# Three of sixteen expert pairs of the last layer spread by TensorE products, where GpSimd scattered all sixteen

## The chip, the cores and the metric

The kernel runs on one core of a Trainium2 chip. The metric is the time of one execution on the device in microseconds (us), the median of several. A core has TensorE (PE, with its weight loads shown as PEld), VectorE (DVE), ScalarE (ACT), GpSimd (POOL) and SyncE (SP), each with its own instruction queue; they meet at semaphores. DMAs are issued by SP and by POOL and carried out by 16 DMA engines.

## The reference

The model has four layers, each a cross attention and a feed forward, on x of 4 x 256 tokens by 256 features (T = 1024 tokens, D = 256). Only the last feed forward is touched, a mixture of 32 experts (beside 32 idle ones that compute nothing):

```python
logits = xf @ w_cls.T                       # 1024 x 64
scores = softmax(logits); topk_idx = top_k(scores + bias, 8)
w = scores at topk_idx, normalised, * 1.5   # w_r of real experts, w_z of idle ones
buf[e, pos] = xf[token]                     # up to CAP = 128 tokens for each expert
gu = buf @ w_gate_up[e]; act = silu(g) * u  # 256 -> 2 x 128
y = act @ w_down[e]                         # 128 -> 256
out = sum over the chosen experts of w_r * y[e, pos], * (1 + sum w_z)
x = x + tanh(g_ffn[3]) * out
```

## The kernel before

Each expert takes a block of P = 128 slots, each holding a token's row number or a spare row past the 1024 real ones. After the router, `slot_row[:, e]` holds these numbers for expert e. `rows3` in DRAM holds each token's normalised row (256 floats) with its 32 weights (tanh of the gate included) behind it. Two tensors in DRAM, `sums3[0]` and `sums3[1]`, are the sums: the first begins as x, the second as zeros; even experts add into the first, odd ones into the second.

The loop goes over 16 pairs of experts (pair i is experts 2i and 2i+1). For each pair:

- GpSimd gathers the 128 rows of each expert into `xg` (8 buffers, `XSLOTS`) with an indirect DMA (line 2792).
- TensorE turns them by four transposes (line 2853, into `gT_ps`, two PSUM banks), ScalarE copies the result to `xgT` (line 2902), TensorE makes gate and up (line 2864, 8 products of 128 x 128 x 128 in float32, each shown as two matmul records), ScalarE and VectorE make silu(g) * u (lines 2908, 3003, 3007), and TensorE makes the down product (line 2872, two products of 128 x 128 x 256, four records, into `dn3_ps`, two PSUM banks).
- VectorE's `rows_out` multiplies by the weight (line 2998) into `y3`, which has `YSLOTS` = 4 buffers: expert e waits until the scatter of expert e - 4 has landed.
- GpSimd adds the 128 rows of each expert into `sums3[e % 2]` by an indirect DMA with an add (line 2800, the scatter). Scatter e waits for y3 of e, and for the scatter of e - 2, which adds to the same tensor, to land.

GpSimd's queue is written out by hand: gathers 0 to 7, then for each e the scatter of e and the gather of e + 8. TensorE's is: transposes of pairs 0 and 1, gate and up of pair 0, then for each i gate and up of i + 1, down of i, transposes of i + 2. After the loop SP waits for all 32 scatters, loads both sums back in `OUT_PARTS` = 4 parts (8 DMAs of 256 KB, line 2783), VectorE adds the two for each part (line 3020), and SP stores each part of the output.

## Time and profile before

| what | us |
|---|---|
| median of 3 runs | 1023.79 |
| lowest and highest of them | 1021.54, 1033.04 |
| the profiled execution's own time | 1029.15 |
| span of the profiled execution | 1027.3 |
| busy in the span: PE, DVE, ACT, POOL | 789.0, 621.6, 412.8, 314.8 |
| first gather of the last expert loop, from the span's start | 900.86 |
| first and last scatter of it, start | 914.98, 1008.93 |

The profiled execution is one run of its own, so steps are summed against its span of 1027.3 us and then carried to the median. Times in rows of the trace are microseconds from the span's start. The mean granted TensorE clock over the span is 0.877 of full speed.

### The profile page before, as it was taken

The numbers are of one execution on the slowest core, as the hardware profiler recorded it, in microseconds if no ns is written. First come the engines' busy times: TensorE is split into PE (matmuls) and PEld (weight loads), VectorE is DVE, ScalarE is ACT, GpSimd is POOL, SyncE is SP. The second block draws the span as 40 slices with busy tenths as digits, with TensorE's granted clock in tenths as the row PEclk, the third lists the DMA queues.
The fourth block names the chain that finished last, engine by engine and source line by source line (L and its number), as shares of the span: only waits on it lengthen the run. The fifth ranks groups of instructions, "written<-read, shape, count | busy, mean of one in ns | idle before, by whom it ended". The sixth has DMA issues, their size and how long they took to land.

```text
span 1027.3 us, 15358 instructions
## 1 busy us (share of the span) xinstructions
PE 789.0 (77%) x5378; PEld 544.8 (53%) x5378; DVE 621.6 (61%) x1692; ACT 412.8 (40%) x984; POOL 314.8 (31%) x375
## 2 busy tenths in 40 slices
PE   7897899998899829776789999998875563266660
PEld 5576456566788729663445555555442232255550
DVE  2554566674787664335658789787865876732221
ACT  1342233331122202221478778988874542121110
POOL 1410100001232106435414336052221232068872
PEclk9898899999899859997989999999995665579885
DMA  9400000000000065984200000000008500135546
GB/s 331 148 1 0 1 1 1 0 1 1 1 1 1 32 218 181 298 264 144 66 1 10 4 2 12 2 2 2 2 1 352 196 1 41 42 77 88 88 77 148
DMA packets 30857, 72.87 MB, mean 71 GB/s; under 512 B 6806, under 2 KB 17751, under 8 KB 29404
## 3 DMA queue, kind: packets, MB, share of 16 engines
q1 hardware_dynamic: 22332, 56.67, 15.7%
q0 software_dynamic: 8448, 15.21, 7.8%
q8 instruction: 44, 0.72, 0.3%
q14 instruction: 33, 0.27, 0.1%
HBM read 57.69 MB, written 14.17 MB: 70 GB/s over the span
## 4 chain that ended last, share of the span: by engine, by line
PE 57%; DVE 21%; issue 8%; ACT 8%; DMA 4%; POOL 2%; SPq 1%; DVEq 0%; POOLq 0%; ACTq 0%
PE psum L1883 5%; PE psum L712 4%; PE psum L2864 4%; PE psum L1835 3%; PE psum L1901 3%; PE psum L1384 3%; PE psum L1861 3%; PE psum L743 3%; PE psum L1121 2%; ACT attn_region L1992 2%; DVE attn_region L2069 2%; DMA l_sums<-ffn_region,scratch 2%; PE psum L1061 2%; PE psum L362 2%; PE psum L1393 1%
## 5 line engine op out<-in xcount | busy, mean ns | idle before, releaser
L1992 ACT ACTIVATE attn_region<-attn_region 128x256 f32<-128x256 f32 x256 | 126.6, 499 | 5.8 <-DVE attn_region L2074 5.2
L2069 DVE CUSTOM_DVE_ANT_0 attn_region<-psum,attn_region 128x256 f32<-128x256 f32 x256 | 93.1, 419 | 36.1 <-PE psum L1861 32.1
L1883 PE MATMUL psum<-ident,attn_region 128*128 128x128 f32 x640 | 107.2, 292 | 10.1 <-ACT scratch L2005 8.8
L1883 PEld LDWEIGHTS psum<-ident,attn_region 128*128 128x128 f32 x640 | 69.3, 144 | 62.6 <-issue 46.5
L201 POOL TENSOR_TENSOR ln_rstd<-ln_mv,minus_half 128x2 f32<-128x2 f32 x20 | 14.2, 712 | 235.2 <-DVE ln_mv L185 216.3
L2005 ACT ACTIVATE scratch<-psum 128x512 f32<-128x512 f32 x120 | 69.6, 587 | 21.4 <-PE psum L1883 21.2
L712 PE MATMUL psum<-ffn_region,xT 128*128 128x512 f32 x128 | 62.8, 630 | 0.0
L1783 POOL TENSOR_TENSOR scratch<-attn_region 128x512 f32<-128x512 f32 x16 | 20.4, 1273 | 131.3 <-ACT attn_region L1995 130.1
L2800 POOL DMA_INDIRECT l_sums<-ffn_region,scratch x32 | 50.6, 1580 | 18.0 <-DVE ffn_region L2998 8.8
L1901 PE MATMUL psum<-scratch,attn_region 128*32 128x128 f32 x1024 | 55.2, 288 | 0.9 <-ACT scratch L2011 0.9
L2998 DVE TENSOR_SCALAR ffn_region<-psum,scratch 128x256 f32<-128x256 f32 x32 | 14.7, 482 | 64.9 <-PE psum L2872 58.3
L1992 ACT ACTIVATION_READ_ACCUMULATOR attn_region<-attn_region 128x1 f32 x256 | 49.0, 191 | 0.0
L2864 PE MATMUL psum<-scratch,attn_region 128*128 128x128 f32 x256 | 39.0, 317 | 9.8 <-ACT scratch L2902 7.6
L1477 POOL DMA_INDIRECT scratch<-l_rows,scratch x32 | 30.5, 953 | 45.4 <-DVE scratch L1610 22.9
L1020 POOL TENSOR_TENSOR scratch<-scratch 128x256 f32<-128x256 f32 x32 | 25.8, 812 | 59.0 <-DVE scratch L1209 58.4
L2792 POOL DMA_INDIRECT scratch<-l_rows,scratch x32 | 31.6, 987 | 38.5 <-DMA l_rows<-scratch 29.0
L2864 PEld LDWEIGHTS psum<-scratch,attn_region 128*128 128x128 f32 x256 | 36.0, 225 | 13.1 <-ACT scratch L2902 10.3
L1861 PE MATMUL psum<-attn_region 32*128 32x512 f32 x256 | 37.8, 660 | 5.8 <-DVE attn_region L2074 4.1
L1384 PE MATMUL psum<-scratch,ffn_region 128*128 128x128 f32 x256 | 32.0, 278 | 12.9 <-issue 12.9
L712 PEld LDWEIGHTS psum<-ffn_region,xT 128*128 128x128 f32 x128 | 24.4, 201 | 26.0 <-issue 25.5
L1384 PEld LDWEIGHTS psum<-scratch,ffn_region 128*128 128x128 f32 x256 | 29.8, 192 | 15.3 <-issue 15.3
L1434 DVE SCALAR_TENSOR_TENSOR scratch<-scratch,psum 128x256 f32<-128x256 f32 x20 | 8.4, 421 | 46.9 <-ACT scratch L1421 46.9
(396 smaller groups left out, 1836.3 us busy)
## 6 DMA issues: line engine op xcount, KB each, us to landing
ffn_region<-in_f_experts_dram SPq DMA_DIRECT2D x33, 384.0 KB, 5.1
attn_region<-in_f_experts_dram SPq DMA_DIRECT2D x4, 3072.0 KB, 20.4
l_expert_rows<-prob SPq DMA_DIRECT2D x16, 256.0 KB, 4.5
ffn_region<-in_f_w_dram SPq DMA_DIRECT2D x1, 2048.0 KB, 11.0
attn_region<-in_l_wo_dram SPq DMA_DIRECT2D x1, 2048.0 KB, 19.6
attn_region<-in_l_w_dram SPq DMA_DIRECT2D x1, 1536.0 KB, 6.5
ffn_region<-in_f_gate_dram SPq DMA_DIRECT2D x1, 1408.0 KB, 6.8
attn_region<-in_l_w_dram SPq DMA_DIRECT2D x4, 256.0 KB, 4.7
```

The costliest lines, as they stand in the source:

```text
L712: ins = pe.matmul(ps[:, n * BANK:(n + 1) * BANK], xT[:, c, j * P:(j + 1) * P], f0_w[:, w, c, n * BANK:(n + 1) * BANK], start=(c == 0), sto ...
L743: ins = pe.matmul(y0_ps, hidT[:, g, :], f0_down[:, g, :], start=(g == 0), stop=(g == I0 // P - 1))
L1384: ins = pe.matmul(gu3_ps[i % 2][:, k, a, :], weights(i, k)[:, at:at + P], xgT[:, i % 2, k, c, :], start=(c == 0), stop=(c == C - 1))
L1861: ins = pe.matmul(l2_sc[g], l2_qT[rows, b % 2, c, j * P:(j + 1) * P], l2_kdiag[rows, c, 2 * half:2 * half + 2, :].rearrange("p a k -> p (a ...
L1883: ins = pe.transpose(l2_pt_ps[n % 2][:, t * P:(t + 1) * P], probs[:, t, g * P:(g + 1) * P], ident[:, :])
L1901: ins = pe.matmul(l2_o_ps[rows, 0, c, :], l2_vwide[:, b % 2, at:at + W], turned, start=(h == 0 and e == 0), stop=(h == HQ - 1 and e == 1))
L1992: ins = act.activation(ps, ps, ACT.Exp, bias=l2_neg[:, u % 2, r, g:g + 1], accum_out=l2_sum[:, j, h:h + 1])
L2005: act.activation(flat(l2_probT[:, n % NQ, :, :]), l2_pt_ps[n % 2], ACT.Copy).then_inc(s_pt, 1)
L2069: st.mark(dve.tensor_tensor_reduce(out=l2_prob[:, u % 2, g, r * S:(r + 1) * S], in0=l2_sc[g][:, r * S:(r + 1) * S], in1=l2_mask[:, b % 2, ...
L2792: pool.indirect_dma_start(xg[:, e % XSLOTS, :], None, rows3[:, :], bass.IndirectOffsetOnAxis(ap=slot_row[:, e:e + 1], axis=0))\
L2800: pool.indirect_dma_start(sums3[e % 2][:, :], bass.IndirectOffsetOnAxis(ap=slot_row[:, e:e + 1], axis=0), y3[:, e % YSLOTS, :], None, comp ...
L2864: ins = pe.matmul(gu3_ps[i % 2][:, k, a, :], f3_w[:, 2 * i + k, at:at + P], xgT[:, i % 2, k, c, :], start=(c == 0), stop=(c == C - 1))
```

## The change

Pairs 5, 10 and 15 (`SPREAD3`) are no longer scattered. Their weighted rows go to a buffer of their own (`spread_y`), and TensorE puts them in their tokens' places: VectorE makes for each of the two experts a matrix of marks, 128 slots by 1024 token rows, which is 1 where the slot's row number equals the name of the row (`row_names`, a new input of 512 KB loaded by SP), and TensorE multiplies the marks with the weighted rows, eight products of 128 x 128 x 256 for each expert, into four PSUM banks that stay open as sums over the three pairs. The banks are cleared first by a product with zeros each. In TensorE's queue the 12 steps (four products each) stand behind the transposes of the following loops: pair 5 in loops 6 to 9, pair 10 in loops 11 to 14, pair 15 after the loop. At the end VectorE adds the PSUM sums to x, part by part, after the two sums from DRAM.

To free four banks, the transposes' and the down product's PSUM go from two banks to one each, with the waits that this asks for. The remaining 13 pairs (`ADDED3`) use `y3` and the two sums in DRAM as before, counted by their place among the 13. The rest is one more VectorE instruction for each half of the slots, `slot_at_row`, which is `slot_row` in float32.

```diff
+        SPREAD3 = (5, 10, 15)
+        ADDED3 = [i for i in range(PAIRS3) if i not in SPREAD3]
+        row_names = ffn_region.take([P, T])
+        row_marks = ffn_region.take([P, 2, T])
+        spread_y = ffn_region.take([P, 2, D])
+        y_of = lambda e: spread_y[:, e % 2, :] if e // 2 in SPREAD3 else y3[:, 2 * (ADDED3.index(e // 2) % 2) + e % 2, :]
...
+        gT3_ps = bank(1).rearrange("p (e c s) -> p e c s", e=2, c=C)
+        down3_ps = bank(5).rearrange("p (e d) -> p e d", e=2)
+        spread_ps = [bank(n) for n in (0, 2, 6, 7)]
...
+            sp.dma_start(row_names, A["f3_row_names"]).then_inc(s_f3_load, 16)
...
-                sp.wait_ge(s_sum3[k], 16 * (E3 // 2))
+                sp.wait_ge(s_sum3[k], 16 * len(ADDED3))
...
             def scatter(e):
+                n = ADDED3.index(e // 2)
                 pool.wait_ge(s_y3, 2 * FIRST3 + e + 1)
-                if e >= 2:
-                    pool.wait_ge(s_sum3[e % 2], 16 * (e // 2))
+                if n:
+                    pool.wait_ge(s_sum3[e % 2], 16 * n)
...
             for e in range(E3):
-                scatter(e)
+                if e // 2 in ADDED3:
+                    scatter(e)
...
             def turn_rows(i):
-                pe.wait_ge(s_gT_out, TURNED3 + i - 1)
+                pe.wait_ge(s_gT_out, TURNED3 + i)
...
             def down(i):
                 pe.wait_ge(s_hid3, FIRST3 + i + 1)
-                pe.wait_ge(s_y3, 2 * (FIRST3 + i - 1))
+                pe.wait_ge(s_y3, 2 * (FIRST3 + i))
...
+            def spread_rows(n, k, half):
+                pe.wait_ge(s_row_marks, n + 1)
+                pe.wait_ge(s_y3, 2 * (FIRST3 + SPREAD3[n] + 1))
+                for t in range(half * NT // 2, (half + 1) * NT // 2):
+                    ins = pe.matmul(spread_ps[t // 2][:, t % 2 * D:(t % 2 + 1) * D], row_marks[:, k, t * P:(t + 1) * P],
+                                    spread_y[:, k, :], start=False,
+                                    stop=(n == len(SPREAD3) - 1 and k == 1 and t % 2 == 1))
+                ins.then_inc(s_spread, 1)
+
+            def clear(a):
+                pe.matmul(spread_ps[a], ident[:, :], zeros[:, 0:BANK], start=True, stop=False)
+
+            steps = [(n, k, half) for n in range(len(SPREAD3)) for half in range(2) for k in range(2)]
+            first_step = {i + 1 + s: 4 * n + s for n, i in enumerate(SPREAD3) for s in range(4)}
...
                 if i + 2 < PAIRS3:
                     turn_rows(i + 2)
+                if i < len(spread_ps):
+                    clear(i)
+                if i in first_step:
+                    spread_rows(*steps[first_step[i]])
+            for step in steps[-4:]:
+                spread_rows(*step)
...
             def rows_out(i):
+                if i in SPREAD3:
+                    dve.wait_ge(s_spread, 4 * SPREAD3.index(i))
                 for k in range(2):
                     e = 2 * i + k
-                    if e >= YSLOTS:
-                        dve.wait_ge(s_sum3[e % 2], 16 * (e // 2 - YSLOTS // 2 + 1))
+                    if i in ADDED3[2:]:
+                        dve.wait_ge(s_sum3[k], 16 * (ADDED3.index(i) - 1))
...
+            def rows_marked(i):
+                n = SPREAD3.index(i)
+                dve.wait_ge(s_spread, 4 * n)
+                for k in range(2):
+                    ins = dve.tensor_scalar(row_marks[:, k, :], row_names, slot_at_row[:, 2 * i + k:2 * i + k + 1], None, ALU.is_equal)
+                ins.then_inc(s_row_marks, 1)
...
                 if i + 1 < PAIRS3:
                     hidden(i + 1)
+                if i + 1 in SPREAD3:
+                    rows_marked(i + 1)
...
-                dve.tensor_tensor(x[:, part, :], x[:, part, :], others[:, part, :], ALU.add).then_inc(s_res, NT // OUT_PARTS)
+                st.done(dve.tensor_tensor(x[:, part, :], x[:, part, :], others[:, part, :], ALU.add))
+                dve.wait_ge(s_spread, 4 * len(SPREAD3) - 2 + 2 * (h * 2 // OUT_PARTS))
+                dve.tensor_tensor(x[:, part, :].rearrange("p t d -> p (t d)"), x[:, part, :].rearrange("p t d -> p (t d)"),
+                                  spread_ps[h], ALU.add).then_inc(s_res, NT // OUT_PARTS)
```

## Rows read from the trace of the kernel before

**Rows 1.** Windows of the last loop: length, busy time by engine, granted clock, DMA share, GB/s

```profile
915.00:925.00 10.00, 7.45 (x53) 6.43 (x54) 4.09 (x11) 2.21 (x5) 8.17 (x7) 1.00 0.44 69
...
955.00:965.00 10.00, 8.29 (x42) 7.38 (x43) 2.05 (x6) 1.58 (x3) 7.96 (x7) 0.66 0.51 84
...
993.00:1013.00 20.00, 4.67 (x28) 3.56 (x28) 4.08 (x10) 0.98 (x2) 11.05 (x8) 0.75 0.47 53
```

**Rows 2.** GpSimd's instructions in order of time: start, length, line, idle before

```profile
946.93 1.59 POOL L2800 DMA_INDIRECT l_sums<-ffn_region,scratch  x1 [0.30 <-DVE ffn_region L2998]
948.82 0.99 POOL L2792 DMA_INDIRECT scratch<-l_rows,scratch  x1 [0.30 <-issue]
950.12 1.59 POOL L2800 DMA_INDIRECT l_sums<-ffn_region,scratch  x1 [0.30 <-issue]
...
990.30 1.00 POOL L2792 DMA_INDIRECT scratch<-l_rows,scratch  x1 [0.30 <-issue]
991.60 1.59 POOL L2800 DMA_INDIRECT l_sums<-ffn_region,scratch  x1 [0.30 <-issue]
993.49 1.56 POOL L2800 DMA_INDIRECT l_sums<-ffn_region,scratch  x1 [0.30 <-DVE ffn_region L2998]
996.20 1.55 POOL L2800 DMA_INDIRECT l_sums<-ffn_region,scratch  x1 [1.15 <-DMA l_sums<-ffn_region,scratch]
999.51 1.55 POOL L2800 DMA_INDIRECT l_sums<-ffn_region,scratch  x1 [1.76 <-DVE ffn_region L2998]
```

**Rows 3.** Chain that ended last, in order of time: start, length, what

```profile
937.11 2.05 PE psum L2864 x16
939.16 0.87 PE psum L2872 x4
940.03 2.15 issue
942.18 0.64 PE psum L2853 x4
...
942.85 0.61 ACT scratch L2902
...
957.11 3.79 PE psum L2864 x16
...
993.49 5.29 DMA l_sums<-ffn_region,scratch
...
1004.44 3.75 DMA l_sums<-ffn_region,scratch
...
1008.93 3.77 DMA l_sums<-ffn_region,scratch
...
1015.98 7.96 DMA ffn_region<-l_sums
...
1024.03 0.69 DVE x L3020
```

**Rows 4.** VectorE's instructions in order of time, last loop and end

```profile
984.75 0.48 DVE L2998 TENSOR_SCALAR ffn_region<-psum,scratch 128x256 f32<-128x256 f32 x1 [3.14 <-PE psum L2872]
...
997.53 0.48 DVE L2998 TENSOR_SCALAR ffn_region<-psum,scratch 128x256 f32<-128x256 f32 x1 [3.09 <-PE psum L2872]
...
1016.86 0.69 DVE L3020 TENSOR_TENSOR x<-x,ffn_region 128x512 f32<-128x512 f32 x1 [12.64 <-DMA ffn_region<-l_sums]
```

**Rows 5.** GpSimd in order of time, the earlier expert stage

```profile
481.17 1.16 POOL L1493 DMA_INDIRECT ffn_region<-l_expert_rows,scratch  x1 [0.30 <-issue]
482.64 0.95 POOL L1493 DMA_INDIRECT ffn_region<-l_expert_rows,scratch  x1 [0.30 <-issue]
```

**Rows 6.** VectorE in order of time, the same stretch

```profile
481.43 0.73 DVE L195 TENSOR_SCALAR xn<-x,ln_mv,ln_rstd 128x256 f32<-128x256 f32 x2
```

**Rows 7.** Instructions of line 2312: shortest, median, longest in ns

```profile
L2312 DVE TENSOR_SCALAR ffn_region<-ffn_region x2: 952/1284/1616, 575.0 to 669.1; 128x2816 f32<-128x2816 f32 x1, 128x1536 f32<-128x1536 f32 x1
```

**Rows 8.** Costliest groups by form, VectorE, line 2080

```profile
L2080 DVE TENSOR_TENSOR attn_region<-psum,attn_region 128x1024 f32<-128x1024 f32 x16 | 19.6, 1224 | 0.6
```

More of the change, by code:

```diff
@@ L158, in flamingo @@
         s_const = sem("const_set")
-        s_gates = sem("gates_set")
         s_dve = sem("vector_step")
@@ L2719, in flamingo @@
         slot_row = scratch.take([P, E3], mybir.dt.uint32)
+        slot_at_row = scratch.take([P, E3])
         spread_at = scratch.take([P, HALF3, LO3])
@@ L2749, in flamingo @@
         s_sum3 = [sem(f"expert_rows_added_{k}") for k in range(2)]
+        s_row_marks = sem("rows_of_pair_marked")
+        s_spread = sem("expert_rows_spread_by_products")
         place_ps = bank(7)[:, 0:NT * E3]
@@ L2796, in scatter @@
             def scatter(e):
+                n = ADDED3.index(e // 2)
                 pool.wait_ge(s_y3, 2 * FIRST3 + e + 1)
-                if e >= 2:
-                    pool.wait_ge(s_sum3[e % 2], 16 * (e // 2))
+                if n:
+                    pool.wait_ge(s_sum3[e % 2], 16 * n)
                 pool.indirect_dma_start(sums3[e % 2][:, :], bass.IndirectOffsetOnAxis(ap=slot_row[:, e:e + 1], axis=0),
-                                        y3[:, e % YSLOTS, :], None, compute_op=ALU.add).then_inc(s_sum3[e % 2], 16)
+                                        y_of(e), None, compute_op=ALU.add).then_inc(s_sum3[e % 2], 16)
             pool.wait_ge(s_f3_dve, ROWS_A)
@@ L2869, in down @@
                 pe.wait_ge(s_hid3, FIRST3 + i + 1)
-                pe.wait_ge(s_y3, 2 * (FIRST3 + i - 1))
+                pe.wait_ge(s_y3, 2 * (FIRST3 + i))
                 for k in range(2):
-                    ins = pe.matmul(dn3_ps[i % 2][:, k, :], hid3[:, i % 2, k, :], f3_w[:, 2 * i + k, 2 * D:3 * D],
+                    ins = pe.matmul(down3_ps[:, k, :], hid3[:, i % 2, k, :], f3_w[:, 2 * i + k, 2 * D:3 * D],
                                     start=True, stop=True)
                 ins.then_inc(s_dn3, 1)
+            def spread_rows(n, k, half):
[10 more added lines that the diff above has]
+            first_step = {i + 1 + s: 4 * n + s for n, i in enumerate(SPREAD3) for s in range(4)}
             turn_rows(0)
@@ L2973, in rows_of @@
                                          in1=found_in[:, 0, half3(h)], op0=ALU.mult, op1=ALU.add).then_inc(s_f3_dve, 1)
+                st.done(dve.scalar_tensor_tensor(out=slot_at_row[:, half3(h)], in0=slot_ps[h], scalar=float(NT),
+                                                 in1=found_in[:, 0, half3(h)], op0=ALU.mult, op1=ALU.add))
             marks(0)
@@ L2993, in rows_out @@
             def rows_out(i):
+                if i in SPREAD3:
+                    dve.wait_ge(s_spread, 4 * SPREAD3.index(i))
                 for k in range(2):
                     e = 2 * i + k
-                    if e >= YSLOTS:
-                        dve.wait_ge(s_sum3[e % 2], 16 * (e // 2 - YSLOTS // 2 + 1))
-                    dve.tensor_scalar(y3[:, e % YSLOTS, :], dn3_ps[i % 2][:, k, :], xg[:, e % XSLOTS, D + e:D + e + 1], None,
+                    if i in ADDED3[2:]:
+                        dve.wait_ge(s_sum3[k], 16 * (ADDED3.index(i) - 1))
+                    dve.tensor_scalar(y_of(e), down3_ps[:, k, :], xg[:, e % XSLOTS, D + e:D + e + 1], None,
                                       ALU.mult).then_inc(s_y3, 1)
+            def rows_marked(i):
[4 more added lines that the diff above has]
+                ins.then_inc(s_row_marks, 1)
             def hidden(i):
@@ L3008, in hidden @@
                                          in1=gu3_ps[i % 2][:, :, 1, :], op0=ALU.mult, op1=ALU.mult).then_inc(s_hid3, 1)
+            dve.wait_ge(s_f3_load, 16 * 5)
             hidden(0)
@@ L3168, in laid_out @@
     a["f3_bias"] = rows(inp["L3_ffn_bias"])
+    a["f3_row_names"] = rows(np.arange(T, dtype=f).reshape(P, NT).T)
     a["upto"] = np.triu(np.ones((P, P), f))
```

4 lines of the change are left out of this document (2 added, 2 removed).

## The prediction, made before the changed kernel ran

> **What bounds the kernel now.** The change touches only the last expert loop and what follows it, 127 us of a span of 1027.3 us. I read first the windows of that loop: TensorE is busy 7.45 us of 10 near its beginning, GpSimd 8.17 [rows 1]. The next view is GpSimd's own timeline. A scatter takes 1.59 us, the gap behind it 0.30, a gather 0.99, a gap again: from the scatter of expert 10 to that of expert 11 are 3.19 us [rows 2], 6.38 for a pair. From the scatter of expert 0 (914.98) to that of expert 25 no gap is over 0.31 us; the first and last of these scatters are in the table ahead and in [rows 2]. So GpSimd's queue sets the pace.
>
> The chain of waits goes through TensorE all the same, and this is where a reader can go wrong. It shows, for each pair, 2.05 us of gate and up, 0.87 of down, 2.15 called "issue", 0.64 of transposes and 0.61 of ScalarE's copy [rows 3]. The 2.15 us that wait for nothing the profile names stand ahead of the transposes, whose input is a gather: they are TensorE waiting for a transfer that GpSimd issued late. TensorE needs 4.2 us of the 6.38.
>
> After the last gather (990.30) a second pattern begins. The scatter of expert e waits for that of e - 2 to land. Expert 25's starts at 993.49 and takes 5.29 us to land, 27's starts at 999.51, 29's at 1004.44 and lands 3.75 later, 31's at 1008.93 and lands 3.77 later, at 1012.70 [rows 2, 3]. Then come SP's eight loads, the last of which lands 7.96 us after its issue, and VectorE's last addition of 0.69 us at 1024.03 [rows 3].
>
> **The scatters removed.** Each takes 1.59 + 0.30 = 1.89 us out of GpSimd's queue [rows 2].
>
> - Pairs 5 and 10: four scatters, 7.56 us. Expert 25's scatter then starts at 993.49 - 7.56 = 985.93.
> - Pair 15: after expert 25 the odd chain has steps to 27, 29 and 31. Without 31 it ends when 29 has landed, 1004.44 + 3.75 = 1008.19 in today's times, in place of 1012.70: 4.51 us [rows 3]. The even chain is a step shorter too.
>
> Together 12.07 us, if nothing else becomes late.
>
> **TensorE's new work.** A step of spread_rows is four products of 128 x 128 x 256. Two such products, the down step, take 0.87 us [rows 3], so a step is 1.74. It stands behind the transposes, while ScalarE copies for 0.61 us, so 0.65 of it costs nothing. A loop with a step takes 0.64 + 1.74 + 2.05 + 0.87 = 5.30 us against the 6.38 of the GpSimd queue; it fits. The four clearing products have 512 columns each, as many as one down step, 0.87 us each; two of them lengthen a loop by 0.2 us at the beginning, when VectorE's rows are needed by GpSimd only several us later, and I count nothing.
>
> Is the weighted row there when the earlier scatter wants it? Expert 24's is made at 984.75 + 0.48 = 985.23 [rows 4], and its scatter would start at 991.60 - 7.56 = 984.04. So TensorE must come forward too. It can: the gathers that it waits for in pair 13 (the only ones ahead of down 12) are issued behind one removed pair, 3.78 us sooner, and the step costs 1.74 - 0.65 = 1.09 on that path. 985.23 - 3.78 + 1.09 = 982.5, some 1.5 us in time. Expert 28's is made at 998.01 today [rows 4]; with both removed pairs ahead of pair 15's gathers, and TensorE then running at its own 5.30 us per loop, I get about 993, against a scatter of expert 29 at about 996.9 (985.93 + 5.29 + 0.73 + 4.20 + 0.73, the spacing of today's chain).
>
> **One buffer in place of two.** The transposes wait for ScalarE's copy of the pair before, which gate and up of that pair has waited for already: nothing. Down i waits for VectorE's rows of pair i - 1. In VectorE's queue these stand at most 1 us behind down i - 1, except when they wait for a buffer of y3; the gather that TensorE awaits ahead of its next down is issued later than the scatter that frees this buffer. Nothing in the loop; in the tail down 15 waits for expert 25's scatter to land (985.93 + 5.29 = 991.2), which is before hid3 of pair 15 is ready (about 994).
>
> **VectorE's marks.** Two comparisons of 128 x 1024 for each spread pair. None like it is in the trace. Line 2312, one input, 128 x 1536 and 128 x 2816, takes 952 and 1616 ns [rows 7], 0.52 ns for each column more, so 0.69 us; an addition of 128 x 1024 takes 1.22 [rows 8]. I take 0.69, for a comparison with one input is nearer to line 2312. They stand between hidden and rows_out, where VectorE idles 3.1 us for TensorE [rows 4]: hidden. The wait for s_spread ahead of pair 10's marks is for a step that TensorE has then just done, and behind it are 2.92 us of gate, up and down.
>
> But the marks run beside GpSimd's queue, which is the bound. In the earlier expert stage a gather takes 1.16 us with two VectorE scalings of 128 x 256 from SBUF to SBUF (0.73 us together) inside it, and 0.95 in the next undisturbed one [rows 5, 6]: 0.21 lost for 0.73. For 1.38 us of marks that makes 0.40, for pairs 5 and 10 0.80 us. Pair 15's fall where GpSimd waits for landings. The bounds are 0 and the full length, 4 x 1.22 = 4.9 us.
>
> The Trainium skill ("SBUF — State Buffer", section "Who interferes with whom") speaks against this change here: it says that a VectorE instruction in a two-port mode and GpSimd exclude each other on a shared pair of ports for the whole instruction, and that a DMA issued by GpSimd then cannot get its descriptors written. The trace agrees that there is such a cost, 0.21 us, but not its full 0.73 [rows 5, 6]; by the page the sum would lose the whole length of the marks, which is the second rival's case.
>
> **The end.** Each of the four parts gets a second addition, from PSUM, of 128 x 512. Line 2080 reads PSUM too, at 1.22 us for twice the columns [rows 8], and line 3020 takes 0.69 [rows 4]: 0.69, and 0.04 for the step between them. Only the last part's is on the path, 0.73 us. Pair 15's products: down 15 done at about 995.2, its rows at 996.6 with the marks ahead of them, four steps to 1003.6; the clock was 0.75 in this stretch [rows 1], and at half speed they would end at 1010.5. They are needed at 1016.86 - 12.07 + 0.69 = 1005.5 (the first two) and, with the four parts' additions evenly spread from 1016.86 to 1024.03, at about 1010 (the last two) [rows 3, 4]. Cover is there; at half speed it is used up to the last half microsecond.
>
> SP's load of row_names, 512 KB, goes out two DMAs ahead of the store that the first gather waits for, on a queue that idles until VectorE has the weights: no cost. slot_at_row is two instructions of about 0.2 us, the first on a side path that TensorE passes while it waits for gathers: no cost.
>
> **The sum.** -7.56 - 4.51 + 0.73 + 0.80 = -10.54 us. Against the profiled execution: span 1016.8, own time 1018.6. The profiled execution lies 5.4 us above the median of 1023.79, which is rest of the kernel and not this loop, so I take the difference over: 1013.3 us.
>
> **Rivals.**
>
> 1. TensorE falls behind in places. At the half clock gate and up take 3.79 us in place of 2.05 [rows 3], and in one window the mean clock was 0.66 [rows 1]. A loop with a step that falls wholly into such a stretch takes some 10 us, 3.6 more than GpSimd's pair, against a reserve of 1.5 us at expert 24. One such stretch at a bad place costs 2 us, two 4 to 5. For it: today's loop has such stretches, and the table's first scatter to its last is 94 us, long enough for several. Against it: TensorE is busier, hence fewer waits ahead of which it slows. 1015 to 1018 us.
> 2. The marks stop GpSimd for their whole length. Four times 0.69 us in place of the 0.80 counted, 2 us worse, or 4.1 worse at 1.22: 1015.3 to 1017.4 us. The row against it is the 0.21 of [rows 5].
> 3. Slower: TensorE becomes the bound of the loop. At 5.30 us for a loop at full clock it would need more than 6.38 + 12.07/9 = 7.7 us in each of the nine loops from 6 to 14, that is a mean granted clock under 0.69 all through. At a clock of 0.6 a loop takes 8.8 us, nine loops 79.5 against 57.4, 22 more less 12: 1034 us. Only single windows show such a clock today [rows 1].
> 4. The tail isn't shortened, because pair 15's products are late: with marks, rows and four steps at half clock and TensorE 3 us behind, VectorE's last additions begin at 1014 to 1015, and 3 us of the gain are lost: 1016 us.
>
> **Chances and range.** The forecast (1011 to 1015.5) 0.55; rival 1 0.16; rival 2 0.10; rival 3 0.07; rival 4 0.05; a gain over 12 us, if landings come sooner with fewer transfers, 0.07. Range 1009 to 1020: it takes in rivals 1, 2 and 4 and the bound of the marks, and leaves out rival 3 and the far end of a gain that doesn't appear. A change of 1% is 10.2 us, about what a measurement here tells from none. The forecast lies just on the edge: somewhat over half of its 0.55, and the larger gains, are faster by over 1%, 0.43 in all; within 1% 0.49; slower 0.08.
>
> **What would show it.** GpSimd's timeline: behind the gather of expert 17 two gathers in a row without a scatter, again for 10; gaps of 0.30 us all through up to expert 25's scatter, which starts near 986.7; a gap ahead of a scatter that names VectorE's rows would be rival 1, a gather or scatter of 1.7 us or more beside the marks rival 2. The last scatter lands near 1001.5, VectorE's last addition ends 0.73 later than the landings alone ask. The 12 steps show up as products of 1.74 us with a clock over 0.85. The prediction is wrong if TensorE is busy without a break between pairs 8 and 14 and GpSimd waits for it.

## The result, and the profile after

The changed kernel takes 1019.08 us in the median of 18 runs (1010.60 to 1024.26), the kernel before 1029.62 in the median of 18 (1019.99 to 1034.97). The ratio is 0.9914, with a 95% interval of 0.9887 to 0.9942: 0.9% faster, clear of noise, 6 to 12 us. A second measurement gave 0.9879 (0.9807 to 0.9951), a third 0.9869 (0.9826 to 0.9913). Ratios leave out runs that took over 1.5% longer than the fastest of the same kernel, the slow ones: none in these three measurements, three of ten with pair 15 alone, one of four with pairs 3, 7, 11 and 15, one of 25 of the kernel before in the measurement with the first four experiments.

The page of the profiled execution (span, busy time and share, the granted clock in 40 slices) shows GpSimd 8.8 us less busy and TensorE 19.7 us more:

```profile
span 1016.2 us, 15580 instructions
...
PE 808.7 (80%) x5482; PEld 561.9 (55%) x5482; DVE 628.3 (62%) x1704; ACT 413.1 (41%) x984; POOL 306.0 (30%) x369
...
PEclk9799899999899968998879999999997666559898
```

GpSimd's instructions in order of time, changed kernel:

```profile
916.79 1.63 POOL L2813 DMA_INDIRECT l_sums<-ffn_region,scratch  x1 [4.31 <-DVE ffn_region L3037]
...
936.00 1.59 POOL L2813 DMA_INDIRECT l_sums<-ffn_region,scratch  x1 [0.30 <-issue]
937.90 1.44 POOL L2804 DMA_INDIRECT scratch<-l_rows,scratch  x1 [0.30 <-issue]
...
947.91 0.99 POOL L2804 DMA_INDIRECT scratch<-l_rows,scratch  x1 [0.30 <-issue]
949.20 0.95 POOL L2804 DMA_INDIRECT scratch<-l_rows,scratch  x1 [0.30 <-issue]
950.46 0.95 POOL L2804 DMA_INDIRECT scratch<-l_rows,scratch  x1 [0.30 <-issue]
951.71 1.62 POOL L2813 DMA_INDIRECT l_sums<-ffn_region,scratch  x1 [0.30 <-issue]
...
967.68 1.72 POOL L2813 DMA_INDIRECT l_sums<-ffn_region,scratch  x1 [0.30 <-issue]
969.71 1.14 POOL L2804 DMA_INDIRECT scratch<-l_rows,scratch  x1 [0.31 <-issue]
...
986.46 1.59 POOL L2813 DMA_INDIRECT l_sums<-ffn_region,scratch  x1 [0.30 <-issue]
988.35 1.56 POOL L2813 DMA_INDIRECT l_sums<-ffn_region,scratch  x1 [0.30 <-issue]
...
993.29 1.55 POOL L2813 DMA_INDIRECT l_sums<-ffn_region,scratch  x1 [0.78 <-DMA l_sums<-ffn_region,scratch]
...
998.07 1.56 POOL L2813 DMA_INDIRECT l_sums<-ffn_region,scratch  x1 [0.86 <-DVE ffn_region L3037]
```

These answer to [rows 2]. Scatters and gathers have their old lengths and gaps of 0.30 us. From 947.91 three gathers follow each other: pair 5's two scatters are gone. The 1.44 beside 0.99 at 937.90, and 1.72 and 1.14 at 967.68 and 969.71, stand beside the marks; the kernels that make no marks in the loop have no such long ones. Expert 25's scatter starts at 988.35, 71.56 us after the first; before it was 993.49 - 914.98 = 78.51. Experts 26 to 29 follow (29 at 998.07), and the first load back goes 10.7 us earlier (1002.02 for 1012.76), though the loop began 1.8 us later.

VectorE's instructions in order of time (line 3044 the marks, 3037 the weighted rows, 3069 and 3071 the two additions):

```profile
937.72 1.41 DVE L3044 TENSOR_SCALAR ffn_region<-ffn_region,scratch 128x1024 f32<-128x1024 f32 x2
...
984.23 0.87 DVE L3037 TENSOR_SCALAR ffn_region<-psum,scratch 128x256 f32<-128x256 f32 x2 [3.91 <-PE psum L2886]
...
993.86 0.88 DVE L3037 TENSOR_SCALAR ffn_region<-psum,scratch 128x256 f32<-128x256 f32 x2 [3.15 <-PE psum L2886]
...
995.59 1.54 DVE L3044 TENSOR_SCALAR ffn_region<-ffn_region,scratch 128x1024 f32<-128x1024 f32 x2
...
1005.79 0.69 DVE L3069 TENSOR_TENSOR x<-x,ffn_region 128x512 f32<-128x512 f32 x1 [7.89 <-DMA ffn_region<-l_sums]
...
1012.06 0.69 DVE L3069 TENSOR_TENSOR x<-x,ffn_region 128x512 f32<-128x512 f32 x1
1012.84 0.69 DVE L3071 TENSOR_TENSOR x<-x,psum 128x512 f32<-128x512 f32 x1
```

Marks take 0.75 us each (two in 1.41, for the second starts before the first has ended). Expert 24's row, made at 984.23 + 0.48, is there 1.75 us ahead of its scatter at 986.46; expert 29's is ready at 994.74, its scatter starts at 998.07 (the gap of 0.86 ahead of it names VectorE's rows, which had long been made: it was the landing of expert 27's scatter). The fourth part's first addition starts right behind the third part's second, with no wait for a load named: at the end it is VectorE's own additions that follow each other.

The chain of waits shows a loop with a step, and it answers to [rows 3]:

```profile
959.82 0.87 PE psum L2886 x4
960.69 0.44 PE psum L2867 x4
961.12 1.73 PE psum L2894 x8
962.85 1.78 PE psum L2878 x16
964.64 0.87 PE psum L2886 x4
...
974.16 3.60 PE psum L2878 x16
```

Down, transposes, step, gate and up, with nothing between them: 959.82 to 964.64, 4.82 us. The transposes take 0.44 and gate and up 1.78, where [rows 3] has 0.64 and 2.05; here no wait stands ahead of either. One gate and up (974.16) still runs at half speed, 3.60 us; no gap in GpSimd's queue followed. Pair 15's products, and six windows (columns as in [rows 1]):

```profile
998.05 7.14 PE L2894 MATMUL psum<-ffn_region 128*128 128x256 f32 x32 [1.34 <-DVE ffn_region L3037]
```

```profile
915.00:925.00 10.00, 9.10 (x59) 7.07 (x58) 4.14 (x11) 2.35 (x5) 6.81 (x5) 1.00 0.34 56
...
935.00:945.00 10.00, 6.30 (x31) 4.71 (x29) 4.46 (x10) 1.08 (x3) 8.17 (x7) 0.83 0.49 83
945.00:955.00 10.00, 8.78 (x50) 7.69 (x50) 1.82 (x5) 1.58 (x3) 7.87 (x8) 0.83 0.55 98
955.00:965.00 10.00, 10.00 (x68) 9.23 (x67) 3.24 (x8) 2.29 (x5) 8.17 (x7) 1.00 0.56 90
...
985.00:995.00 10.00, 10.00 (x66) 9.23 (x65) 3.62 (x10) 1.63 (x4) 7.24 (x5) 1.00 0.54 69
995.00:1005.00 10.00, 8.63 (x39) 6.82 (x37) 2.80 (x6) 0.00 (x0) 3.20 (x2) 1.00 0.53 89
```

The products end at 1005.19, at full clock. The first addition from PSUM, at 1006.58, needs only the first two of pair 15's four steps, done at about 1001.6; the last two are needed by the third part's, at 1011.40. So they are 5 and 6 us in time. TensorE is busy all through 955 to 965, at a clock of 1.00 where the kernel before had 0.66 in the like-numbered window [rows 1]; in 935 to 955, ahead of pair 5's first steps for the most part, the changed kernel has 0.83 where the kernel before had 1.00.

A look at single executions needs a stretch that leaves out what varies ahead of the loop. I take it from the start of the first scatter to the end of VectorE's last addition, in three pieces: to the last gather (GpSimd's queue), from there to SP's first load back (the scatter chain), and from there to the end (loads and additions). All numbers are us from each kernel's own trace.

| kernel | first gather at | to last gather | to loads | to end | stretch |
|---|---|---|---|---|---|
| before | 900.86 | 75.32 | 22.46 | 11.96 | 109.74 |
| before, second profile | 901.61 | 75.30 | 20.98 | 10.70 | 106.98 |
| after | 902.43 | 68.37 | 16.86 | 11.51 | 96.74 |
| after, second profile | 908.23 | 68.40 | 16.28 | 11.14 | 95.82 |
| after, third profile | 907.27 | 68.11 | 16.45 | 11.47 | 96.03 |
| scatters kept, products of zeros | 892.88 | 75.64 | 21.38 | 11.45 | 108.47 |
| scatters left out, no products | 900.59 | 68.09 | 16.31 | 11.21 | 95.61 |
| the same, two buffers | 901.50 | 68.24 | 16.40 | 11.22 | 95.86 |
| only pair 15 | 900.23 | 75.28 | 16.95 | 11.40 | 103.63 |
| only pairs 5 and 10 | 904.38 | 68.49 | 20.84 | 11.58 | 100.91 |
| marks twice | 898.85 | 69.00 | 16.23 | 11.17 | 96.40 |
| pairs 3, 7, 11, 15 | 894.70 | 65.15 | 16.70 | 11.51 | 93.36 |
| the same, PSUM sum first | 904.34 | 64.45 | 16.85 | 10.75 | 92.05 |
| products twice in the loop | 906.53 | 72.29 | 20.02 | 10.65 | 102.96 |

### The profile page after: what moved, and what is told of

Its sections match the earlier page's. It is cut to its first block, busy times and chain, and to the rows that moved or that the text cites. A ratio compares the mean times of both kernels' runs of the same rounds, so it can differ in the third digit from the quotient of the medians.

```text
span 1016.2 us, 15580 instructions
## 1 busy us (share of the span) xinstructions
PE 808.7 (80%) x5482; PEld 561.9 (55%) x5482; DVE 628.3 (62%) x1704; ACT 413.1 (41%) x984; POOL 306.0 (30%) x369
## 4 chain that ended last, share of the span: by engine, by line
PE 57%; DVE 21%; issue 8%; ACT 7%; DMA 4%; POOL 2%; SPq 1%; DVEq 0%; POOLq 0%; ACTq 0%
PE psum L1882 6%; PE psum L711 4%; PE psum L1834 3%; PE psum L2878 3%; PE psum L1900 3%; PE psum L1860 3%; PE psum L742 3%; PE psum L1383 2%; PE psum L1120 2%; ACT attn_region L1991 2%; DVE attn_region L2068 2%; PE psum L361 2%; PE psum L1060 2%; DMA ffn_region<-in_f_experts_dram 2%; PE psum L295 1%
## 5 line engine op out<-in xcount | busy, mean ns | idle before, releaser
L2813 POOL DMA_INDIRECT l_sums<-ffn_region,scratch x26 | 41.5, 1595 | 14.1 <-issue 6.1
L1860 PE MATMUL psum<-attn_region 32*128 32x512 f32 x256 | 37.8, 661 | 5.9 <-DVE attn_region L2073 4.1
L2878 PE MATMUL psum<-scratch,attn_region 128*128 128x128 f32 x256 | 36.1, 302 | 2.1 <-ACT scratch L2937 1.4
```

What stands on the lines that cost most here:

```text
L1860: ins = pe.matmul(l2_sc[g], l2_qT[rows, b % 2, c, j * P:(j + 1) * P], l2_kdiag[rows, c, 2 * half:2 * half + 2, :].rearrange("p a k -> p (a ...
L2813: pool.indirect_dma_start(sums3[e % 2][:, :], bass.IndirectOffsetOnAxis(ap=slot_row[:, e:e + 1], axis=0), y_of(e), None, compute_op=ALU.ad ...
L2878: ins = pe.matmul(gu3_ps[i % 2][:, k, a, :], f3_w[:, 2 * i + k, at:at + P], xgT[:, i % 2, k, c, :], start=(c == 0), stop=(c == C - 1))
```

## The experiments

**Two profiles again: is 13 us in the stretch luck?** The kernels are unchanged.

> The kernel before, unchanged, for a second profile. The question is how much of the distance between two profiles lies ahead of the changed loop: the first gather starts at 900.9 us before the change, 902.4 after it, and at 892.9, 900.6, 900.2 and 904.4 in the four experiments, which have the same code up to there. Theory, this is variation of single executions: the first gather falls anywhere between 890 and 906, while the stretch from the first scatter to the last addition repeats within 1 us of 109.7. Rival, the stretch itself varies by several us with TensorE's clock, and 109.7 was a long one: 107 or less.

> The changed kernel, unchanged, for a second profile. Theory: the stretch from the first scatter to the last addition is 96.7 us again within 1 us, and the first gather lies anywhere between 890 and 906. Rival: the 13 us that the stretch gained in the first pair of profiles were luck, and it is 100 here, which would explain why the medians differ by 8.9 us.

> The changed kernel once more, unchanged. Two profiles each give 109.7 and 107.0 us for the stretch from the first scatter to the last addition before the change and 96.7 and 95.8 after it, 12.1 us between the means, while the whole kernel's ratio of 0.9914 with its interval of 0.9887 to 0.9942 stands for 8.9 us, 6.0 to 11.6. Theory, the stretch is the whole difference and the rest is spread of single executions ahead of it: the stretch is 96 us a third time and the ratio falls near 0.988. Rival, something of the change costs 3 us ahead of the loop in most executions: the ratio stays at 0.991 or above though the stretch is 96.

Measured: the kernel before against itself 0.9995 (0.9965 to 1.0025). The stretch is 106.98 us the second time, 2.8 less than the first, so the limit of 1 us that I set was too tight, the rival's bound of 107 was just met, and part of the 13 us was luck: the first piece repeats within 0.02, the other two vary by over a us each, with how soon DMAs land (expert 27's scatter starts 6.02 and 4.43 us behind expert 25's, and the last of the eight loads lands 11.18 and 9.92 us after the first is issued). TensorE's clock, which the rival named, isn't needed for it. After the change it is 96.74, 95.82, 96.03. Means 108.36 and 96.20: 12.2 us gained, 7.0 in GpSimd's queue (75.31 to 68.29), 5.2 in the scatter chain (21.72 to 16.53), nothing in the rest (11.33 to 11.37). That is 1.2% of the kernel. The mean of before rests on two profiles 2.8 us apart, so every gain below that is taken against it is good to about 1.4 us, but for those in the first piece. The third ratio, 0.9869, lies where the theory put it; the first, 0.9914, had an interval that just misses 12.2 us. Weighted by their intervals the three give 0.990, 10.4 us. The rival, a cost of 3 us ahead of the loop, isn't borne out by the third measurement, but 1.8 us between 10.4 and 12.2 stay within what these runs can't tell. The first gather, which I had put between 890 and 906, started at 908.23 and 907.27 in these two profiles of the changed kernel.

**The cost alone.**

```diff
-        ADDED3 = [i for i in range(PAIRS3) if i not in SPREAD3]
+        ADDED3 = list(range(PAIRS3))
-        y_of = lambda e: spread_y[:, e % 2, :] if e // 2 in SPREAD3 else y3[:, 2 * (ADDED3.index(e // 2) % 2) + e % 2, :]
+        y_of = lambda e: y3[:, 2 * (ADDED3.index(e // 2) % 2) + e % 2, :]
...
+            st.done(dve.tensor_copy(spread_y.rearrange("p k d -> p (k d)"), zeros[:, 0:2 * D]))
             hidden(0)
```

> All 32 scatters stay as before the change; the marks, the 48 products, the four clears and the second additions are made as well, but the products multiply rows that are zero, so the sum is that of the kernel before. This is the cost of the new work alone, without the gain. Measured from the start of the first scatter to the end of VectorE's last addition, the kernel before takes 109.7 us (914.98 to 1024.72) and the changed one 96.7 (916.79 to 1013.53). Theory, GpSimd's queue and the scatter chain set the time and TensorE has room: 109.7 + 0.8 for the second addition of the last part + 0.7 for what the marks of pairs 5 and 10 take from GpSimd = 111.2, and GpSimd's gaps stay 0.30 us. Rival, the products make TensorE the bound in places and the changed kernel paid for it: 114 or more, with gaps ahead of scatters that name VectorE's rows. Whole kernel: 1.5 us slower by the theory, within noise.

Measured: the ratio is 1.0023 (0.9986 to 1.0061), the stretch 108.47 against the mean of 108.36. The first piece is 0.33 longer than before (75.64 to 75.31), the other two together are no longer. 48 products, four clears, six marks and four additions cost 0.3 us where GpSimd sets the pace, and that is what the three instructions beside the marks are longer by (0.07, 0.11 and 0.15 us). The forecast of 1.5 was too high by the second addition and by half of what the marks take. The rival falls: no gap in the loop is over 0.31 us.

**The gain alone, and one buffer against two.** No marks, products, clears or second additions; pairs 5, 10 and 15 are in no sum. The second kernel has `gT_ps[i % 2]` and `dn3_ps[i % 2]` back, with the waits of before:

```diff
-                pe.wait_ge(s_gT_out, TURNED3 + i)
+                pe.wait_ge(s_gT_out, TURNED3 + i - 1)
-                pe.wait_ge(s_y3, 2 * (FIRST3 + i))
+                pe.wait_ge(s_y3, 2 * (FIRST3 + i - 1))
```

> The scatters of pairs 5, 10 and 15 are left out, and so are the marks, the products, the clears and the second additions: the rows of six experts are missing from the sum. This is the gain without its cost. Theory: the stretch is that of the changed kernel, 96.7, less 0.8 for the addition and 0.7 for the marks beside GpSimd = 95.2 us. Rival, the products cost more than that somewhere (TensorE late, a lower clock): 93 or less. If the scatter chain is not what sets the tail, the stretch stays at 97.

> As the kernel with scatters left out and no products (e2_no_spread, 95.6 us; six experts' rows missing from the sum), but with two PSUM banks each for the transposes and the down product, and their looser waits, as before the change. Theory, one bank costs nothing: 95.6 within 1 us, and 68.1 us from first scatter to last gather. Rival, the wait for VectorE's rows ahead of down holds TensorE back in the tail: 94 or less.

Each of the two kernels has one long gap in GpSimd's loop, here the scatter behind it, first without and then with two buffers:

```profile
956.84 1.59 POOL L2813 DMA_INDIRECT l_sums<-ffn_region,scratch  x1 [0.78 <-DVE ffn_region L3029]
...
957.89 1.59 POOL L2811 DMA_INDIRECT l_sums<-ffn_region,scratch  x1 [0.96 <-DVE ffn_region L3027]
```

Measured: 95.61 (ratio 0.9886, 0.9830 to 0.9942) and 95.86. The changed kernel's mean is 96.20, so the new work costs 0.6 us here, 0.2 of it in the first piece. One buffer costs nothing: the stretch is 0.25 longer with two. But the 0.2 hides two things that nearly cancel. In the kernels without products one scatter waited for VectorE's rows, 0.48 and 0.66 us longer than a usual gap; the first of them stands behind a gate and up of 3.75 us, at half clock, in a window (945 to 955) with a mean clock of 0.72. The changed kernel has no such wait in three profiles, and pays for its marks instead. Without these waits and without what the instructions beside the marks are longer by (0.73, 0.72 and 0.48 us in the changed kernel's profiles), the first piece is 67.6 to 67.7 us in all five. The four removed scatters are worth 7.7 us, and the marks 0.5 to 0.7.

**The parts.**

```diff
-        SPREAD3 = (5, 10, 15)
+        SPREAD3 = (15,)
```

```diff
-        SPREAD3 = (5, 10, 15)
+        SPREAD3 = (5, 10)
-            for step in steps[-4:]:
-                spread_rows(*step)
```

> Only pair 15 is spread by products, the other fifteen are scattered. Theory, the tail's chain of scatters with the wait for the one two before loses a step: 109.7 - 4.5 + 0.8 = 106.0 us, or 105 if the landings become as short as in the changed kernel. Rival, the tail is set by TensorE or by the loads back: 109 or more. The loop ahead of it is as before the change, 78.5 us from the first scatter to that of expert 25.

> Pairs 5 and 10 are spread by products, pair 15 is scattered. Theory: 78.5 - 7.56 + 0.7 = 71.7 us from the first scatter to that of expert 25, as in the changed kernel (71.6), and the tail as before the change: 109.7 - 7.56 + 0.7 + 0.8 = 103.7 us in all. Rival, removed scatters in the loop are given back because the tail waits for TensorE: 106 or more. The sum of this kernel's gain and that of the one with pair 15 alone should be that of the changed kernel plus 0.8 (the second addition is paid in both).

Measured: pair 15 alone 103.63 (ratio 0.9918, 0.9879 to 0.9957), pairs 5 and 10 alone 100.91 (0.9892, 0.9857 to 0.9927). Against the mean of before they gain 4.7 and 7.5 us, together 12.2, as much as the changed kernel. Each does it in its own piece: pair 15 leaves the first at 75.28 and takes 4.8 from the second, pairs 5 and 10 take 6.8 from the first and leave 20.84 of the second. They are independent, and neither is given back later. The second addition doesn't show as a cost paid twice. Both stretches are shorter than forecast (106.0 or 105, and 103.7): the forecasts started from 109.7, the longer of the two profiles of before. Expert 25's scatter starts 78.47 and 71.67 us after the first, as forecast (78.5 and 71.7). The ratio of pair 15 alone leaves out three runs of 1026.7 to 1029.5 us; with all ten its median of 1024.39 is 0.5% under the 1029.76 of before, and which of the two is nearer isn't settled.

**The marks and GpSimd.**

```diff
                 for k in range(2):
+                    st.done(dve.tensor_scalar(spare_marks, row_names, slot_at_row[:, 2 * i + k:2 * i + k + 1], None, ALU.is_equal))
                     ins = dve.tensor_scalar(row_marks[:, k, :], row_names, slot_at_row[:, 2 * i + k:2 * i + k + 1], None, ALU.is_equal)
```

> The changed kernel with each comparison made twice, the first one into a buffer that nobody reads. In the changed kernel the gather beside pair 5's marks takes 1.44 us where its neighbours take 0.99, and beside pair 10's a scatter takes 1.72 against 1.59 and a gather 1.14 against 0.99: 0.73 us in all for 2.83 us of marks. Theory, marks and GpSimd get in each other's way in proportion: twice the marks, 1.3 to 1.6 us in all, the time to expert 25's scatter 72.3 us in place of 71.6. Rival 1, exclusion for the whole length: 2.8 us more. Rival 2, the longer instructions have another cause: no change.

GpSimd's timeline with marks made twice, the instructions beside pair 5's and pair 10's, and between them the one long gap in the loop:

```profile
935.45 1.53 POOL L2805 DMA_INDIRECT scratch<-l_rows,scratch  x1 [0.30 <-issue]
937.29 1.70 POOL L2814 DMA_INDIRECT l_sums<-ffn_region,scratch  x1 [0.30 <-issue]
...
956.22 1.59 POOL L2814 DMA_INDIRECT l_sums<-ffn_region,scratch  x1 [0.65 <-DVE ffn_region L3038]
...
967.67 1.25 POOL L2805 DMA_INDIRECT scratch<-l_rows,scratch  x1 [0.30 <-issue]
969.23 1.70 POOL L2814 DMA_INDIRECT l_sums<-ffn_region,scratch  x1 [0.30 <-issue]
```

Measured: 0.54, 0.11, 0.26 and 0.11 us over the undisturbed 0.99 and 1.59, 1.02 in all for twice the marks against 0.73 for once. The first piece is 0.7 longer than the changed kernel's, 69.00 to 68.29, and expert 25's scatter starts 72.18 us after the first, where 72.3 was forecast for a cost in proportion. That the forecast came out is partly luck: 0.35 of the 0.7 us are the gap at 956.22, a wait for VectorE's rows (0.65 in place of 0.30), and only the other half stands beside the marks. An exclusion for the full length of the four added marks, 3.0 us, isn't seen. Nor is a cost in proportion shown: marks made once cost 0.33 to 0.87 us in the five profiles that have them for both pairs (0.73, 0.72 and 0.48 in the changed kernel, 0.33 with the scatters kept, 0.87 with pairs 5 and 10 alone), so 1.02 for twice as many is little above what one kernel and the next differ by. What decides how much a mark costs stays open.

TensorE's products ran at half clock in two places here, in pair 5's first step and through most of pair 15's. The two rows, and VectorE's first addition from PSUM:

```profile
949.51 3.26 PE L2895 MATMUL psum<-ffn_region 128*128 128x256 f32 x8
...
997.69 10.00 PE L2895 MATMUL psum<-ffn_region 128*128 128x256 f32 x32 [2.81 <-DVE ffn_region L3038]
```

```profile
1004.38 0.69 DVE L3073 TENSOR_TENSOR x<-x,psum 128x512 f32<-128x512 f32 x1 [0.28 <-PE psum L2895]
```

The step took 3.26 us in place of 1.89, and TensorE then worked without a break up to the down product whose rows the scatter at 956.22 waited for. This has the form of the prediction's first rival, at 0.35 us. Pair 15's products took 10.00 us in place of 7.14 and ended at 1007.69; the first part's addition waited 0.28 us for them, the later ones not at all, and the last piece is 11.17 us, no longer than with products at full clock. That is the fourth rival's case in part, and it cost nothing at the end.

**The end of TensorE's reserve.**

```diff
                 for t in range(half * NT // 2, (half + 1) * NT // 2):
+                    if n < 2:
+                        pe.matmul(spread_ps[t // 2][:, t % 2 * D:(t % 2 + 1) * D], row_marks[:, k, t * P:(t + 1) * P],
+                                  zeros[:, 0:D], start=False, stop=False)
```

> The changed kernel with each of the 32 products of pairs 5 and 10 preceded by one of the same shape that adds zeros; pair 15's stay single. This looks for the end of TensorE's reserve. A loop with a step takes 4.82 us in the changed kernel (0.44 transposes, 1.73 step, 1.78 gate and up, 0.87 down) and would take 6.55, just over GpSimd's 6.38. Theory, the reserve is as small as I reckoned (1.5 us at expert 24): TensorE sets the pace from pair 7 on, eight loops at 6.55 give back most of what the scatters freed, GpSimd's timeline shows gaps that name VectorE's rows, and the stretch from the first scatter to the last addition is 100 to 103 us in place of 96. Rival, the loop hides far more TensorE work than that: 97 or less.

GpSimd's scatters that waited, and the windows of that part of the loop:

```profile
965.29 1.59 POOL L2813 DMA_INDIRECT l_sums<-ffn_region,scratch  x1 [2.25 <-DVE ffn_region L3040]
...
989.16 1.63 POOL L2813 DMA_INDIRECT l_sums<-ffn_region,scratch  x1 [2.05 <-DVE ffn_region L3040]
...
1002.06 1.55 POOL L2813 DMA_INDIRECT l_sums<-ffn_region,scratch  x1 [3.04 <-DVE ffn_region L3040]
...
1008.60 1.55 POOL L2813 DMA_INDIRECT l_sums<-ffn_region,scratch  x1 [3.14 <-DVE ffn_region L3040]
```

```profile
965.00:985.00 20.00, 19.55 (x120) 17.66 (x118) 6.89 (x17) 3.31 (x7) 15.63 (x13) 1.00 0.49 77
985.00:1010.00 25.00, 24.71 (x151) 22.69 (x152) 7.28 (x19) 3.51 (x8) 14.64 (x11) 1.00 0.40 63
```

Measured: 102.96, as the theory said. From 965.29 the long gaps name VectorE's rows, 2.25, 0.47, 0.49, 0.38, 2.05, 3.04 and 3.14 us, and TensorE is busy 44.3 of 45 us at full clock. Now TensorE is the bound, and 6.8 of the 12.2 us are gone. Eight products in a loop pass the edge, the four of the changed kernel don't.

**A fourth pair, and the order of the additions.**

```diff
-        SPREAD3 = (5, 10, 15)
+        SPREAD3 = (3, 7, 11, 15)
```

```diff
-                dve.wait_ge(s_back[h], 32)
-                st.done(dve.tensor_tensor(x[:, part, :], x[:, part, :], others[:, part, :], ALU.add))
+                dve.wait_ge(s_x_back[h], X_BACK[h] + 16)
                 dve.wait_ge(s_spread, 4 * len(SPREAD3) - 2 + 2 * (h * 2 // OUT_PARTS))
-                dve.tensor_tensor(x[:, part, :].rearrange("p t d -> p (t d)"), x[:, part, :].rearrange("p t d -> p (t d)"),
-                                  spread_ps[h], ALU.add).then_inc(s_res, NT // OUT_PARTS)
+                st.done(dve.tensor_tensor(x[:, part, :].rearrange("p t d -> p (t d)"), x[:, part, :].rearrange("p t d -> p (t d)"),
+                                          spread_ps[h], ALU.add))
+                dve.wait_ge(s_back[h], 16)
+                dve.tensor_tensor(x[:, part, :], x[:, part, :], others[:, part, :], ALU.add).then_inc(s_res, NT // OUT_PARTS)
```

> Four pairs by products, 3, 7, 11 and 15. GpSimd's queue loses two more scatters, 3.78 us, and gains 0.4 for the marks. TensorE has a step in each loop from 4 to 15: 5.3 us for a loop at full clock (measured 4.8 in the changed kernel, where a step's first product overlaps). Theory, TensorE still has room: the stretch is 96.7 - 3.4 = 93.3 us. Rival, TensorE becomes the bound: pair 15's products, which end at 1005.2 in the changed kernel (88.4 us after the first scatter), end no earlier, gaps ahead of scatters name VectorE's rows, and the stretch is 95 or more.

> Four pairs by products (3, 7, 11, 15), and at the end VectorE adds the PSUM sums to x as soon as the part of the first sum has landed, and the second sum from DRAM last, with a semaphore of its own for each. Theory, the second addition of the last part leaves the path: 0.8 us less than the four-pair kernel's 93.4, 92.6, and the first two parts' waits for pair 15's products (1.55 and 0.79 us there) cost nothing. Rival, the loads of both sums land so close together that VectorE's eight additions are the bound after the products: 93.4.

Measured: four pairs 93.36 (forecast 93.3), ratio 0.9774 (0.9745 to 0.9803), median 1007.48: faster than the kernel before. Against the changed kernel the stretch is 2.8 us shorter, more than its three profiles differ by (0.9). The ratio stands for 23 us, of which the stretch shows 15. The profiled execution began its loop early (894.7), and the ratio rests on three runs of 1006 to 1008 us without the fourth, of 1025; the mean of all four, 1011.5, is 1.6% under the kernel before. So the ratio probably overstates, and by how much isn't settled. TensorE's room is nearly used, as two of its rows and two of VectorE's show:

```profile
952.55 1.13 PE L2886 MATMUL psum<-attn_region,scratch 128*128 128x256 f32 x4 [1.29 <-DVE scratch L3053]
...
992.44 8.80 PE L2894 MATMUL psum<-ffn_region 128*128 128x256 f32 x32 [2.38 <-DVE ffn_region L3037]
```

```profile
997.92 0.69 DVE L3071 TENSOR_TENSOR x<-x,psum 128x512 f32<-128x512 f32 x1 [1.55 <-PE psum L2894]
...
1001.38 0.69 DVE L3071 TENSOR_TENSOR x<-x,psum 128x512 f32<-128x512 f32 x1 [0.79 <-PE psum L2894]
```

Down waits 1.29 us for VectorE, which waited for a step before it could overwrite the marks. The rival's sign is there, if small: three scatters in the loop waited 0.51, 0.47 and 0.70 us for VectorE's rows, 0.8 us over the usual gaps. The first and the third part's addition from PSUM (not the second's, as I wrote above) wait 1.55 and 0.79 us for pair 15's products, which end at 1001.24. With the PSUM sum first:

```profile
1003.98 0.69 DVE L3072 TENSOR_TENSOR x<-x,psum 128x512 f32<-128x512 f32 x1 [3.94 <-PE psum L2896]
...
1008.48 0.69 DVE L3075 TENSOR_TENSOR x<-x,ffn_region 128x512 f32<-128x512 f32 x1 [0.36 <-DMA ffn_region<-l_sums]
```

The stretch is 92.05 (forecast 92.6), ratio 0.9830 (0.9753 to 0.9906). The last piece is 10.75 in place of 11.51, but the kernel before had 10.70 and 11.96 in this piece for one and the same code, so a gain of 0.8 us can't be claimed from one profile each. What the new order does shows behind the last load's landing: from there to the end it is 0.90 us (landing at 1009.65, end at 1010.55), and 2.55 in the other (1000.90, 1003.45). But the loads themselves took longer, 9.85 us from the first issue to the last landing against 8.96. The two ratios' intervals overlap, and I can't say which of these two is faster.

## Why the prediction was right and where it failed

The mechanism held at each step that the rows could show, and the sum nearly: -10.5 us forecast, -12.2 in the stretch (good to about 1.4), -10.4 by the three ratios together. Between the two medians of 18 runs lie 10.54 us, the forecast to the last digit; with an interval of 6 to 12 us that is luck.

- Scatters of pairs 5 and 10: 7.56 forecast, 7.7 measured once waits and marks are taken out. With the marks' toll 6.76 forecast, 7.0 measured in the first piece, 6.8 with these pairs alone.
- The marks: 0.69 us each forecast, 0.75 measured; they take 0.73, 0.72 and 0.48 us from GpSimd in the changed kernel's three profiles, 0.80 was the term. The row of another stage, a gather that grew by 0.21 beside 0.73 us of VectorE, gave a fair size for something that varies from 0.33 to 0.87 over kernels. The Trainium skill's rule that the two exclude each other for a whole VectorE instruction ("SBUF — State Buffer", "Who interferes with whom") names the right two engines, but 2.83 us of marks cost at most 0.87, not 2.83.
- Pair 15: 4.51 forecast, 5.2 in the second piece, 4.8 with pair 15 alone. Part of it is that landings came in less than the 5.29 us of [rows 3]: expert 25's to 27's scatter takes 4.94 us after, 6.02 before, and 4.43 in the second profile of before. That row was a long one.
- The second addition: 0.73 forecast. The last piece doesn't show it, 11.33 without the change and 11.37 with it, but its two parts do. From the last load's landing to the end it is 0.78 us in both profiles of before and 1.50, 1.67 and 1.69 after, 0.84 more. From SP's first issue to that landing it is 11.18 and 9.92 us before and 10.01, 9.47 and 9.78 after, 0.8 less (10.42 and 10.44 in the two kernels that leave the scatters out and have one addition). So the cost was there, and loads that landed sooner made up for it; why they did wasn't tried.
- TensorE: 5.30 us for a loop with a step forecast, 4.82 measured. I took transposes and gate and up with their waits' tails from rows in which TensorE stood still ahead of them. Expert 24's reserve was 1.75 us, forecast 1.5. The wait ahead of pair 10's marks, which I took for none, was 1.37 us, and it had room. Pair 15's products ended at 1005.19, forecast 1003.6.
- One buffer for two, the clears, the load of row_names, slot_at_row: nothing, as forecast; for the first the two-buffer kernel shows it, for the others only that the kernel with all of them and all scatters lost 0.3 us.

The rivals: the first (TensorE late in places) didn't occur in the changed kernel's three profiles, but did once for 0.35 us with the marks made twice, three times for 0.8 us together with four pairs and, without any products, for 0.5 and 0.7 us in the two kernels that leave the scatters out. The second (marks stop GpSimd fully) fell with the changed kernel's own rows and again with the marks made twice, the third (TensorE the bound) needed twice the products, the fourth (pair 15's products late) was 5 us away, and products slowed to 10.00 us cost nothing.

What failed is the last step, the chances, in its premise that a change of 1% is about what a measurement here tells from none. Eighteen runs of each side gave an interval of 0.28% to either side, and told 0.9% from nothing. From the premise I set the forecast "just on the edge" and gave 0.49 to "within 1%" and 0.43 to "faster by over 1%", so that the largest chance read as no clear change; the measured change is within 1% and is a clear gain. The text's own cases held 0.93 for a gain of some size, since three of the four rivals were only smaller gains, and the split at 1% hid this. Three rivals that each cost 2 to 5 us also had 0.31 together, though the reserves that I had worked out (1.5, 3.9 us) spoke against them.

The step from the sum to a time failed too. I carried the sum over to the median of three runs, 1023.79 us, and took the 5.4 us by which the profiled execution lay above it for something outside the loop that wouldn't come again. The median of 18 runs of the same kernel is 1029.62: the three were low by 5.8 us, half of what the change is worth, and the profiled execution was the usual one. So 1019.08 us lies outside the 1011 to 1015.5 that had 0.55, above every rival's time but the third's, and inside the range of 1009 to 1020 only by 0.9 us. Against the right base the same sum gives 1019.1.

## What to carry to other kernels

When one queue sets the pace, count what leaves that queue, then check for each consumer by how much its input is early: the reserve says how much work another engine can take on, and doubling that work shows where it ends. Look at the end of a loop separately: a chain of waits of landing on landing there has its own step, 4.4 to 6.0 us here where the rows were ready, whatever the queue does. Compare single traces by a stretch that begins at the first instruction that the change can move, and split a piece that shows nothing: two effects of 0.8 us cancelled in the last one. And ahead of a forecast in absolute time, see that the base has enough runs; three gave one that was off by half of the effect.

## What the runs showed of the hardware that wasn't expected

More work on TensorE didn't lower its clock: in 955 to 965 it was busy all the time at 1.00, in the kernel with the products twice in 965 to 1010 nearly all the time too. In the loop before, busy 5 to 8 us of 10, single windows had 0.66 and 0.83; in the changed kernel the lowest was 0.83. Over whole executions of the third measurement the mean clock was 0.878 to 0.890 with the change and 0.865 to 0.874 without.

Executions of the same code differ ahead of the loop by more than the change is worth: the first gather starts between 892.9 and 908.2 us. Some of it is there before the first layer's products begin, as the first start of one line's instructions shows (shortest, median, longest in ns, first and last start), in the changed kernel and in the one with scatters kept, whose code up to there is the same:

```profile
L361 PE MATMUL psum<-scratch,probT x128: 243/278/426, 44.0 to 91.5; 128*128 128x34 f32 x128
```

```profile
L361 PE MATMUL psum<-scratch,probT x128: 277/278/299, 37.8 to 81.8; 128*128 128x34 f32 x128
```

44.0 and 37.8 us. It isn't all: the three earliest first gathers (892.9, 894.7 and 898.9) are of the profiles that begin at 37.4 to 38.0 here, but among the other eleven, which begin at 43.9 to 44.9, the first gather still falls anywhere from 900.2 to 908.2. What decides either wasn't tried.
